# Own buffers for two encoder layers, one pool of four PSUM tiles and a new order of the steps

**Trace summary.** The page is one execution under the profiler, slowest core; times in us unless marked ns, Lnnn a source line. Parts: engine busy times, 40 slices in busy tenths (PEclk is TensorE's granted clock), DMA queues, the critical chain, the costliest instruction groups (busy, mean ns, idle before and its releaser), DMA issues.

```text
span 3608.2 us, 73867 instructions
## 1 busy us (share of the span) xinstructions
PE 3098.3 (86%) x27392; PEld 2305.6 (64%) x27392; DVE 2593.7 (72%) x5398; ACT 1637.1 (45%) x3413; POOL 664.9 (18%) x654
## 2 busy tenths in 40 slices
PE   3589998998988989898998898899898898989964
PEld 2466666666666666666666666666666666666643
DVE  4368777777767867777876877777776886777763
ACT  3234445444445444444444544444444544444442
POOL 0122112211111211211211211211211221111110
PEclk7799999999999999999999999999999999999986
DMA  5011111111110111111111111111111111111110
GB/s 175 24 31 33 44 28 33 41 44 36 37 44 21 38 44 43 30 43 26 34 44 44 32 41 34 29 40 44 35 38 34 30 40 44 38 35 44 27 29 22
DMA packets 244259, 142.15 MB, mean 39 GB/s; under 512 B 29312, under 2 KB 243840, under 8 KB 243840
## 3 DMA queue, kind: packets, MB, share of 16 engines
q1 hardware_dynamic: 243840, 136.70, 14.6%
HBM read 48.50 MB, written 12.58 MB: 17 GB/s over the span
## 4 chain that ended last, share of the span: by engine, by line
issue 56%; PE 19%; POOL 10%; DVE 7%; SPq 3%; ACT 3%; DMA 1%; DVEq 1%; POOLq 0%; ACTq 0%
PE ps L503 15%; POOL g_small L1210 3%; SPq L475 2%; POOL x L1226 2%; PE ps L530 1%; POOL v_lo L1220 1%; POOL m_all L1214 1%; PE ps L618 1%; POOL masks L1189 1%; DVE g_small L967 1%; DMA stack_q<-weights_t 1%; POOL a_small L1210 1%; ACT g_z L722 1%; DVE sc L1080 1%; POOL logits L1196 1%
## 5 line engine op out<-in xcount | busy, mean ns | idle before, releaser
L503 PE MATMUL ps<-w_hi,g_ht_hi 128*128 128x384 f16 x1536 | 502.5, 327 | 22.0 <-DVE g_z L925 21.2
L799 ACT ACTIVATE sc<-sc,neg_max 128x128 f32<-128x128 f32 x1536 | 474.9, 391 | 69.4 <-DVE neg_max L1067 66.1
L503 PE MATMUL ps<-w_lo,g_ht_hi 128*128 128x384 f16 x1536 | 501.4, 326 | 0.0
L503 PE MATMUL ps<-w_hi,g_ht_lo 128*128 128x384 f16 x1536 | 501.3, 326 | 0.0
L503 PE MATMUL ps<-a_ht_lo,w_hi 128*128 128x256 f16 x1152 | 345.3, 300 | 17.1 <-issue 17.1
L503 PE MATMUL ps<-a_ht_hi,w_hi 128*128 128x256 f16 x1152 | 347.1, 301 | 5.8 <-DVE a_ht_lo L892 4.6
L503 PE MATMUL ps<-a_ht_hi,w_lo 128*128 128x256 f16 x1152 | 344.3, 299 | 0.0
L503 PE MATMUL ps<-g_ht_hi,w_hi 128*128 128x256 f16 x1152 | 316.2, 274 | 7.7 <-DVE g_ht_lo L899 5.7
L751 ACT ACTIVATE pt_hi<-ps 128x768 f16<-128x768 f32 x256 | 206.1, 805 | 249.1 <-PE ps L674 249.1
L503 PE MATMUL ps<-g_ht_lo,w_hi 128*128 128x256 f16 x1152 | 316.1, 274 | 0.0
L503 PE MATMUL ps<-g_ht_hi,w_lo 128*128 128x256 f16 x1152 | 316.1, 274 | 0.0
(11 more groups left out here) (147 smaller groups left out, 8018.1 us busy)
## 6 DMA issues: line engine op xcount, KB each, us to landing
stack_q<-qk_hi SPq DMA_DIRECT2D x512, 48.0 KB, 2.0
stack_k<-qk_hi SPq DMA_DIRECT2D x512, 48.0 KB, 2.0
adj<-adj SPq DMA_DIRECT2D x128, 128.0 KB, 2.3
x<-x SPq DMA_DIRECT2D x32, 384.0 KB, 4.3
stack_q<-qk_lo SPq DMA_DIRECT2D x256, 48.0 KB, 2.0
stack_k<-qk_lo SPq DMA_DIRECT2D x256, 48.0 KB, 2.0
out<-x SPq DMA_DIRECT2D x32, 384.0 KB, 4.7
adjt<-adj_t SPq DMA_DIRECT2D x32, 128.0 KB, 3.1
```

Source lines behind the costliest of these rows:

```text
L503: mm = pe.matmul(tile, a(k), b(k), start=(k == 0 and n == 0), stop=(k == C - 1 and n == 2))
L799: e = act.activation(sc[:, b % 2, h, :], sc[:, b % 2, h, :], ACT.Exp, bias=neg_max[:, b, h:h + 1])
```

**Timings so far.**

| what | value |
|---|---|
| time, median of 3 | 3600.07 us (3593.81 to 3601.82) |
| the profiled execution, span from first to last instruction | 3608.2 us |
| TensorE busy | 3098.3 us, 86% of the span |
| VectorE busy | 2593.7 us, 72% |
| ScalarE busy | 1637.1 us, 45% |
| GpSimd busy | 664.9 us, 18% |
| mean granted TensorE clock | 0.943 of full speed |

**Computes.**

```python
x = _layernorm(x + _L0_gnn_ref(x, adj, ...), axis=-1)
x = _layernorm(x + _L1_gnn_ref(x, adj, adj, ...), axis=-1)
x = _layernorm(x + _L2_gnn_ref(x, adj, ...), axis=-1)
x = _layernorm(x + _L3_gnn_ref(x, adj, ...), axis=-1)

# L0, a round: bilinear scores, masked by triangles of adj, exp, weighted mean, norm, relu
u = u_left * adj_tri + u_left * diag_mask + u_right * jnp.swapaxes(adj_tri, 1, 2)
delta_exp_u = jnp.exp(u) * adj
attention = delta_exp_u / (jnp.sum(delta_exp_u, axis=2, keepdims=True) + 1e-10)
ctx = jnp.matmul(attention, h_lin)
h = jax.nn.relu(_layer_norm(ctx, ln_a[l], ln_b[l]))

# L2, a round: softmax of h h^T, masked by adj, three projections of h mixed by triangle
ctx = jnp.einsum('bij,bjd->bid', attn * upper, hl) + diag_a[..., None] * hs + jnp.einsum('bij,bjd->bid', attn * lower, hr)
o = (ctx - mean) / jnp.sqrt(var + LN_EPS) * g + beta

# L1 and L3
scores = jnp.einsum('bqhd,bkhd->bhqk', q, k) * scale + bias
out = jnp.einsum('bhqk,bkhd->bqhd', p, v).reshape(b, n, h)
return out @ Wo.T + bo
```

**Change tried.** L0 and L2 each get their own ht_hi, ht_lo, h_l, gated, exp_adj and small; z lies in h_l, and t32 and logits in tiles that are free at the time; a_z and x4 go, and L3 works in x3. The four PSUM tiles become one pool (PLACES says which job fills which), with one semaphore for filled tiles and one for each reading engine. LAG goes into the dashes, and the order of the steps is another. GpSimd, having issued a root, waits until VectorE has used it (all but C1's). The diff, cut:

```diff
-LAG = {"L0": 0, "L1": 0, "L2": 1, "L3": 2}
+PLACES = {
+    0: "L1.S0 L1.S3 L0.H0 L1.P0 L3.K L3.S0 L3.X0 L2.hr0 L2.hs0 L3.X2 L3.P1 L2.hr1",
+    1: "L2.hl1 L2.C1 L0.mL0 L1.S2 L1.X3 L1.P1 L1.T L1.Y L3.S2 L2.I L2.S0 L3.S3 L1.I L1.Q L0.I L3.T",
+    2: "L2.hs1 L0.mR0 L0.U0 L3.I L3.Q L3.V L0.mL1 L0.U1 L3.X1 L2.X0 L2.C0 L1.K L1.V",
+    3: "L1.S1 L2.X1 L3.Y L1.X1 L1.X0 L0.C0 L1.X2 L0.T0 L0.mR1 L3.S1 L0.H1 L0.C1 L2.hl0 L3.P0 L3.X3 L2.T0 "
+       "L2.S1",
+}
+PLACE = {tuple(name.split(".")): n for n, names in PLACES.items() for name in names.split()}
...
 WALK = """
-    -L2:C0.norm -L2:T0 -L1:Q.lo -L2:T0.relu -L3:P1.out -L2:T0.hi -L1:K -L3:T -L1:K.hi -L2:T0.lo -L1:Q.stack_hi
-    -L3:T.hi -L1:K.lo -L1:Q.stack_lo -L2:S1 -L3:T.lo -L2:hl1 -L2:S1.max -L2:S1.exp -L2:hl1.out -L3:Y -L1:V
-    -L3:Y.res -L1:K.stack_hi -L2:hr1 -L2:hr1.out -L2:S1.delta -L3:Y.stats -L1:K.stack_lo -L1:S0 -L3:Y.root
-    -L1:V.out -L2:S1.diag -L1:S0.add -L1:S0.max L2:load -L1:S1 L0:edges -L1:V.hi -L2:X1 -L2:hs1 -L2:hr1.bias
-    L0:load -L2:X1.mask L0:I -L1:S0.exp L0:masks -L1:X0 -L1:S1.add -L2:hs1.out -L1:S2 -L1:S1.max -L2:C1 L0:I.hi
-    -L1:X0.hi L0:I.lo -L1:X0.lo -L1:S2.add L0:mL0 -L2:C1.ctx --L3:store -L1:S2.max -L1:S1.exp -L2:C1.stats
-    -L2:C1.center -L1:X1 -L1:V.lo -L1:X1.hi -L1:X1.lo L0:mL0.hi L0:mR0 L0:mR0.hi L0:mL0.lo -L2:C1.root
-    -L1:S2.exp -L2:C1.apply -L1:P0 -L1:S3 L0:mR0.lo -L2:F.res L0:U0 -L2:F.stats -L2:F.root L0:U0.mask L0:U0.add
-    -L2:F.shift -L2:F.norm L0:U0.exp L0:H0 L0:H0.out L0:U0.adj L3:load -L1:P0.out L3:I -L1:S3.add -L3:Y.shift
-    L3:I.hi -L1:S3.max L0:C0 -L1:xb L3:I.lo -L3:Y.norm -L1:X2 L0:C0.ctx -L1:X2.hi -L1:S3.exp L0:C0.stats L3:Q
-    L0:C0.root L3:Q.hi -L1:X2.lo -L1:X3 L0:C0.shift L0:C0.norm L0:T0 L3:Q.lo -L1:X3.hi L0:T0.relu L0:T0.hi L3:K
-    L3:K.hi -L1:X3.lo L3:Q.stack_hi -L1:P1 L0:T0.lo L3:Q.stack_lo L3:K.stack_hi L1:load -L1:P1.out L0:mL1
-    L3:K.lo -L1:T -L1:T.hi -L1:T.lo L0:mL1.hi L0:mR1 L0:mL1.lo L0:mR1.hi L3:K.stack_lo L0:mR1.lo L3:xb -L1:Y
-    L3:V -L1:Y.res L3:S0 -L1:Y.stats L3:V.out L0:U1 -L1:Y.root -L1:Y.shift L3:S0.add -L1:Y.norm L3:V.hi
-    L3:S0.max -L1:store L0:U1.mask L3:S1 L0:H1 L3:S0.exp L0:U1.add L3:S1.add L2:I L0:U1.exp L3:S1.max L3:V.lo
-    L0:H1.out L3:X0 L2:I.hi L2:I.lo L3:S2 L3:X0.hi L0:U1.adj L3:X0.lo L3:S1.exp L0:C1 L0:C1.ctx L2:S0 L3:S2.add
-    L2:S0.max L0:C1.stats L0:C1.center L3:S2.max L0:C1.root L2:S0.exp L2:hl0 L3:X1 L0:C1.apply L2:hr0 L3:X1.hi
-    L3:S2.exp L3:X1.lo L0:F.res L3:P0 L2:hl0.out L3:S3 L2:S0.delta L0:F.stats L3:P0.out L2:hr0.out L2:X0
-    L0:F.root L0:F.shift L0:F.norm L3:S3.add L2:S0.diag L2:X0.mask L2:hs0 L3:X2 L1:I L2:hr0.bias L2:C0 L3:S3.max
-    L2:hs0.out L3:X2.hi L1:I.hi L3:X2.lo L1:I.lo L3:S3.exp L2:C0.ctx L2:C0.stats L3:X3 L1:Q L3:X3.hi L1:Q.hi
-    L3:X3.lo L3:P1 L2:C0.root L2:C0.shift
+    ---L2:S1.max ---L2:S1.exp ---L2:hr1.out --L1:S1 ---L2:S1.delta ---L2:hs1 --L1:S1.add --L1:S1.max ---L2:X1
+    ---L2:hl1 ---L2:X1.mask --L1:S1.exp ---L2:hs1.out --L1:xb --L1:S0 ----L3:Y ---L2:hr1.bias ---L2:S1.diag
+    ---L2:hl1.out ---L2:C1 --L1:S0.add --L1:S0.max ----L3:Y.res ----L3:Y.stats ---L2:C1.ctx --L1:V.hi -L0:mR0
+    ----L3:Y.root ----L3:Y.shift ---L2:C1.stats ---L2:C1.center ---L2:C1.root --L1:X1 --L1:S3 --L1:S0.exp
+    -L0:mR0.hi ---L2:C1.apply --L1:X1.hi ----L3:Y.norm --L1:S3.add --L1:X1.lo -L0:mL0 -L0:mL0.hi --L1:S3.max
+    --L1:X0 --L1:V.lo ---L2:F.res ----L3:store -L0:H0 -L0:mR0.lo --L1:X0.hi -L0:mL0.lo -L0:U0 --L1:S3.exp
+    ---L2:F.stats ---L2:F.root --L2:load -L0:H0.out --L1:S2 --L1:X0.lo ---L2:F.shift -L0:U0.mask ---L2:F.norm
+    --L1:P0 -L0:U0.add ---L3:I -L0:U0.exp ---L3:I.hi --L1:S2.add --L1:P0.out ---L3:I.lo -L0:U0.adj --L1:X3
+    --L1:S2.max --L1:X3.hi --L1:S2.exp -L0:C0 ---L3:Q -L0:C0.ctx -L0:C0.stats -L0:C0.root -L0:C0.shift --L1:X2
+    --L1:X2.hi -L0:C0.norm --L1:X2.lo ---L3:K ---L3:Q.hi -L0:T0 ---L3:K.hi ---L3:xb --L1:X3.lo --L1:P1 ---L3:Q.lo
+    -L0:T0.relu -L0:T0.hi ---L3:V --L1:P1.out --L1:T ---L3:Q.stack_hi --L1:T.hi ---L3:K.lo -L0:T0.lo -L0:mR1
+    ---L3:V.out ---L3:K.stack_hi --L1:T.lo ---L3:Q.stack_lo -L0:mR1.hi ---L3:K.stack_lo -L0:mR1.lo ---L3:S0
+    ---L3:S0.add ---L3:S0.max -L0:mL1 ---L3:S1 -L0:mL1.hi -L0:mL1.lo ---L3:S0.exp ---L3:S1.add ---L3:S1.max
+    ---L3:S1.exp --L1:Y --L1:Y.res --L1:Y.stats --L1:Y.root -L0:U1 ---L3:S2 -L0:U1.mask ---L3:X0 -L0:H1
+    --L1:Y.shift ---L3:S2.add ---L3:X0.hi --L1:Y.norm -L0:U1.add -L0:U1.exp ---L3:S2.max --L2:I ---L3:X1 -L0:H1.out
+    ---L3:X0.lo --L2:I.hi ---L3:X1.hi -L0:U1.adj --L2:I.lo -L0:C1 -L0:C1.ctx --L2:S0 --L2:S0.max --L2:hr0 --L2:hl0
+    --L2:S0.exp -L0:C1.stats ---L3:V.hi ---L3:S3 -L0:C1.center -L0:C1.root --L2:hr0.out -L0:C1.apply -L0:F.res
+    -L0:F.stats ---L3:X1.lo ---L3:V.lo -L0:F.root --L2:S0.delta ---L3:S2.exp --L2:hs0 --L2:X0 -L0:F.shift
+    -L0:F.norm --L2:hl0.out ---L3:P0 --L2:hr0.bias ---L3:S3.add -L1:I --L2:X0.mask ---L3:S3.max --L2:C0
+    --L2:hs0.out -L1:I.hi ---L3:S3.exp -L1:I.lo L0:edges ---L3:P0.out ---L3:X2 --L2:S0.diag -L1:Q ---L3:X3
+    ---L3:X2.hi --L2:C0.ctx -L1:load --L2:C0.stats -L1:Q.hi --L2:C0.root ---L3:X2.lo -L1:Q.lo --L2:C0.shift
+    ---L3:X3.hi L0:load --L2:C0.norm -L1:K ---L3:X3.lo L0:I -L1:K.hi L0:I.hi -L1:K.lo -L1:Q.stack_lo --L2:T0
+    ---L3:P1 ---L3:P1.out -L1:V --L2:T0.relu L0:I.lo --L2:T0.hi -L1:Q.stack_hi --L3:load -L1:K.stack_hi --L2:T0.lo
+    ---L3:T --L2:S1 ---L3:T.hi -L1:K.stack_lo L0:masks -L1:V.out --L2:hr1 ---L3:T.lo
 """
...
+class Tiles:
+
+
+    def __init__(self, full, read_by, tensors):
+        self.tensors = tensors
+        self.full = Signal(full, {kind: [(job, job, 1) for job in JOBS[kind]] for kind in JOBS})
+        self.read_by = {e: Signal(read_by[e], {kind: [(job, last[2:], 1) for job, last in LAST_READ[kind].items()
+                                                     if last[0] == e] for kind in JOBS}) for e in "VS"}
+        self.users = {n: sorted((WHERE[(k, j)][0], WHERE[(k, j)][1], k, j) for (k, j), p in PLACE.items() if p == n)
+                      for n in PLACES}
+
+    def tile(self, kind, job):
+        return self.tensors[PLACE[(kind, job)]]
+
+    def reader(self, kind, job):
+        return self.read_by[LAST_READ[kind][job][0]].sem
+
+    def user_before(self, kind, job, turn):
+
+        users = self.users[PLACE[(kind, job)]]
+        n = [(k, j) for _, _, k, j in users].index((kind, job))
+        for m in range(n - 1, n - 1 - (MOST_BACK + 2) * len(users), -1):
+            _, back, other, other_job = users[m % len(users)]
+            pair = turn.before(back - users[n][1] - m // len(users))
+            if turn.reg is not None or 0 <= pair.k < PAIRS:
+                return other, other_job, pair
+        return None
...
-        x4 = sb("x4", [P, 2, D])
         x_in = {"L0": x0, "L1": x1, "L2": x2, "L3": x3}
-        x_out = {"L0": x1, "L1": x2, "L2": x3, "L3": x4}
+        x_out = {"L0": x1, "L1": x2, "L2": x3, "L3": x3}
...
-        g_ht_hi = sb("g_ht_hi", [P, C, T], F16)
-        g_ht_lo = sb("g_ht_lo", [P, C, T], F16)
-        m_all = sb("m_all", [P, 4 * C * T], F16)
-        m_hi = [m_all[:, s * 2 * C * T:s * 2 * C * T + C * T].rearrange("p (c t) -> p c t", c=C) for s in range(2)]
-        m_lo = [m_all[:, s * 2 * C * T + C * T:(s + 1) * 2 * C * T].rearrange("p (c t) -> p c t", c=C)
-                for s in range(2)]
-
-        h_r = m_all[:, 0:2 * C * T].bitcast(F32).rearrange("p (g d) -> p g d", g=2)
-        h_s = m_all[:, 2 * C * T:4 * C * T].bitcast(F32).rearrange("p (g d) -> p g d", g=2)
-        h_l = sb("h_l", [P, 2, D + 1])
+        def gnn_tiles(kind):
+
+            tiles = {n: sb(f"{kind}_{n}", shape, dt) for n, shape, dt in (
+                ("ht_hi", [P, C, T], F16), ("ht_lo", [P, C, T], F16), ("h_l", [P, 2, D + 1], F32),
+                ("gated", [P, 2, 2, P], F32), ("exp_adj", [P, 2, P], F32), ("small", [P, 64], F32))}
+
+
+            return {**tiles, "z": tiles["h_l"][:, :, 0:D]}
+
+        G = {kind: gnn_tiles(kind) for kind in ("L0", "L2")}
+        ht = {kind: (G[kind]["ht_hi"], G[kind]["ht_lo"]) for kind in G}
+        logits = G["L0"]["gated"][:, 0]
+        G["L0"]["expu"] = logits
+        G["L2"]["expu"] = sb("expu", [P, 2, P])
         masks = sb("masks", [P, 2, 2, P])
-        gated = sb("gated", [P, 2, 2, P])
-        logits = sb("logits", [P, 2, P])
-        expu = sb("expu", [P, 2, P])
-        exp_adj = sb("exp_adj", [P, 2, P])
-        t32 = sb("t32", [P, C, T])
-        g_z = sb("g_z", [P, 2, D])
-        g_small = sb("g_small", [P, 64])
-
+        m_all = sb("m_all", [P, 4, C * T], F16)
+        m_hi, m_lo = ([m_all[:, 2 * s + n, :].rearrange("p (c t) -> p c t", c=C) for s in range(2)] for n in range(2))
+        h_r = sb("h_r", [P, 2, D])
+        h_s = sb("h_s", [P, 2, D])
+
+
+        G["L0"]["t32"] = m_all[:, 0:2, :].rearrange("p s f -> p (s f)").bitcast(F32).rearrange("p (c t) -> p c t", c=C)
+        G["L2"]["t32"] = h_s[:, :, :].rearrange("p g d -> p (g d)").rearrange("p (c t) -> p c t", c=C)
...
-        a_z = sb("a_z", [P, 2, D])
```

(196 more changed lines are left out.)

376 lines of the change are left out of this document (185 added, 191 removed), and 8 rows, old and new, of the table LAST_READ.

**Estimate beforehand.** TensorE was taken to bound the kernel, though not completely, with 41.6 us idle in the middle 400. 3600 us less 80 in the steady part and 20 at the ends gave 3500 us, 8 times in 10 between 3380 and 3640.

**Effect.** Slower: a run takes 9.1% more time than it did.

The changed kernel takes 3927.32 us (3926.44 to 3928.98, four runs) against 3596.94 us (3592.41 to 3601.82, four runs): the ratio is 1.0911, with a 95% interval of 1.0886 to 1.0936. It is slower by 330 us; 3500 was forecast.

The account below looks back on a forecast made before the run.

Parts of the forecast that it names:

- TensorE bounds the kernel: Middle 400 us: TensorE busy 358.4 us, idle 41.6; matmuls stay as they are, so only the gaps can shrink.
- the transposes' waits for ScalarE's normalisation: Encoder layers' middle and end: 23.1 of 41.6 us idle; 10 us less per 400 us, 80 us in the steady part.
- 3600 - 80 - 20: Whole kernel: 3600 us less 80 in the steady part and 20 at the two ends, giving 3500 us.
- The new wait of GpSimd adds nothing to the sum: GpSimd behind a root: no cost, as a root takes 0.78 us, GpSimd is busy 79.6 of 400, VectorE's use follows soon.
- The 20 us at the two ends: Start and end of the run: a pair passes in fewer turns, since L0 starts late in its turn; 20 us less.
- The way to a slower end: L1.I and L2.I closer to their normalisation: 2.5 us more a pair over 32 pairs, 3680 us; any slower result 0.22.

**Why the prediction was wrong: the order was read for the wait it mends, not for the one it makes.**

The main cause of the loss is the new order of the steps. It brings an attention layer's first scores to within some 13 us of TensorE's work after the Q projection, while the one queue that issues copies needs 17.5 us to issue the 24 that stack Q and K and the last one still has to land. TensorE stands still for 588.7 us in 64 waits ahead of the scores, 27.8 us in 5 before. All its other waits together are 241 us shorter, so its idle time grew by 319 us and the time by 330. Four runs bear it out. With 8 of the 24 copies issued by ScalarE, and the order as it is, the kernel took 3599.97 us, 327 less. With 6 us more of TensorE's work ahead of the scores it took 3633.92. And without the wait of GpSimd in both, the new order took 4036.63 us and the old one, in the new kernel's pool and buffers, 3542.43 (the old one with a few tiles given back and the pool's tiles dealt out as it needs them): the order, with what has to go with it, costs 494 us.

Point by point:

- The forecast said that TensorE bounds the kernel and that the change can only work on its idle time. By the sums that held: busy time stayed at 3097 us, and idle time grew by 319. It held in part by luck, since busy time is not fixed: the same 27392 matmuls took 3052.6 us in the kernel before with GpSimd's wait added, at a mean granted clock of 0.956, and 3139.7 us in the changed kernel without that wait, at 0.895. Against the 3098.3 us of the kernel before, own buffers and pool with the old order took 30 us off it (3068.4), the new order put 71 on (3139.7), and GpSimd's wait took 42 off again: they cancel.
- It said that the transposes' waits for ScalarE's normalisation would fall by a bit less than half, worth 80 us. They fell by more: from 217.4 us (136.4 and 81.0) to 49.9 (17.4 and 32.5) in the whole run, 167.5 less. Not all of that is the order's. With the old order in the new pool and buffers and without GpSimd's wait they were 184.1 us, with the new order, still without it, 90.6. So the buffers and the pool took 33 us, the order 94 and GpSimd's wait 41. The mechanism was right: 127 us by the buffers, the pool and the order where 80 was forecast.
- The step that failed is the sum itself, "3600 - 80 - 20": it priced the new order by the distance between a normalisation and its transpose alone, and took every other distance as unchanged, which put the wait for the stacked Q and K at nothing more. That wait grew by 561 us. A new order moves all distances. The one that mattered is that between Q and the scores, and the trace before told its price: 24 copies at 0.65 us, and in one layer 3.4 us between the end of issuing and the scores, of which some 1.5 us pass until the last copy can be used, as in the kernel after. No row of that queue stands in the forecast; copies that land in 2.0 us, in a kernel that moves 39 GB/s on the mean, don't look like a limit.
- "The new wait of GpSimd adds nothing to the sum" was wrong too, in the other direction. Put alone into the kernel before, and only for L0 and L2, it made it faster by 93 us (3504.77); taken out of the changed kernel, it made it slower by 109. The rows that say so lay in the trace before: 96 shifts on 2 columns took 0.754 us each and 32 more operations behind a root 1.660, while with the wait they take 0.157 and 0.160. One such group is left in the changed kernel: where GpSimd doesn't wait, behind C1's root, 32 operations on 2 columns take 1.409 us each. What a wait there would give is not tested.
- The 20 us at the two ends did not come: they hold 177.0 us of idle time in 200 us each, 179.9 before in 200 and 208.
- The way to a slower end that the forecast named, L1's and L2's first transposes coming closer to the normalisation they wait for, did not happen: these waits fell from 81.0 to 32.5 us. The kernel got slower by another way.

So the parts of the change are of both signs: own buffers and pool with the old order gave 57 us, the wait of GpSimd about 100, and the order took more than both. That the order would be worth having once the queue is out of the way is not shown. With both repairs at once, later scores and 8 copies issued by ScalarE, the wait for the stack fell to 14.5 us and the kernel still took 3584.39: of 574 us less waiting for the stack 231 came back, 150 of them as the softmax's transposes waiting for ScalarE and VectorE.

**What to carry to other kernels.**

Before judging a new order, list every pair of steps that has something slow and serial in between, the issuing of copies too, and compare the work that the old and the new order put between them with what it takes; little slack in the old one is the warning. A queue that moves few bytes can still be the limit by the number of its copies. And a tiny operation that takes five to ten times its usual length may have met another engine: look at what that engine started just before, and see whether its large operation can wait a moment.

**What the runs showed of the hardware.**

The issuing of copies lasts: about 0.65 us each on SyncE's queue (5.25 us for 8) and on ScalarE's (5.17 us for 8) alike, one behind the other, while K's copies land in 2.0 us either way. The Trainium skill, "DMA: Bandwidth & Descriptors", section "Issuing engines are not separate DMA queues", says that initiating copies on several engines saves only the time that the sequencer takes to initiate them, which it calls usually small beside the copy itself. The trace agrees with the first half, since the landing did not change. By the second half, moving copies to another engine would be worth little. One copy's issue is indeed short here beside its landing, but 24 in a row took 17.5 us, and moving 8 of them to ScalarE took 327 us off the kernel.

VectorE is held up by GpSimd: a VectorE operation with two inputs in SBUF that starts 0.08 us after a GpSimd operation of 1.80 us ends with it, after 1.88 us, where the same operation took 0.28 right behind. In the kernel before an operation on 2 columns took 1.76 us beside a GpSimd addition of 1.81 us that had begun 0.07 us earlier (GpSimd's row, then VectorE's):

```profile
1639.31 1.81 POOL L1226 TENSOR_TENSOR x<-x,row_L_bo 128x768 f32<-128x768 f32 x1
...
1639.38 1.76 DVE L967 TENSOR_TENSOR g_small<-g_small 128x2 f32<-128x2 f32 x1
```

The Trainium skill, "SBUF — State Buffer", section "Who interferes with whom", says that a VectorE instruction with two inputs in SBUF contends with a GpSimd instruction that reads SBUF, since its second input comes through an interface that the two share, and that the order of issue decides who is blocked. The trace agrees: in these two places GpSimd started first, and VectorE's operation ended within 0.2 us of GpSimd's.

Behind a long wait TensorE worked at half its clock for a while. In the changed kernel it stood still from 1619.58 to 1627.60 us for the stacked Q and K. Two windows behind that (length, busy time and instructions of the five engines, then the granted clock, DMA share and GB/s):

```profile
1628.20:1631.00 2.80, 2.80 (x11) 1.36 (x10) 1.91 (x2) 0.59 (x2) 0.00 (x0) 0.50 0.00 0
1632.00:1640.00 8.00, 8.00 (x53) 5.13 (x51) 5.70 (x12) 2.16 (x6) 0.00 (x0) 1.00 0.00 0
```

The granted clock was 0.50 at first, the lower of its two levels (1.2 GHz), and then the full 2.4 GHz. The matmuls of 384 columns start 0.32 us apart in the first window and 0.16 in the second. So in this place the wait cost more than its length. What such stretches cost over the whole run is not shown: with 6 us more of TensorE's work ahead of the scores the waits fell from 588.7 to 197.8 us, and TensorE's busy time was 3111.8 us, not less than 3097.4.
